# Small VectorE chains as separate steps in the three-operand form, gates asked sequence by sequence, and a new order of all engines, in a retention and mixture-of-experts kernel

### What does this kernel compute?

```python
xn = _layernorm(x)
out = x + attn(xn) + ffn(xn)

def block(h, p):                       # four times, one after the other
    k, q, v = split(h @ wkqv)
    r = tril(q @ k.T / sqrt(d)) / row_norm
    r = (r / clip(abs(r.sum(-1)), 1)) @ v
    a, gate = split(r @ w1 + b1)
    m = groupnorm(a * silu(gate) @ w2 + b2)   # mean and variance over a whole sequence
    y = m + h
    f = gelu(y @ wf1 + bf1) @ wf2 + bf2
    return layernorm(f + y)

logits = xn @ Wg.T                     # eight experts, the two best, softmax of the two
ffn = sum_e cw_e * (xn @ We_e.T + be_e)
```

### Which lines change?

1. Four small VectorE instructions that were `tensor_scalar` or `tensor_tensor` become `scalar_tensor_tensor` with a second tensor: a new tile of zeros (128 x 4) in in_v, ln_v and ln_off, and in_r broadcast over 128 columns in the normalisation of the input. ln_mr now holds the negated product, and ln_off adds one to it.
2. Chains that were one step on VectorE become several steps of the list: norm_aggr gives up norm_veps, norm_offsets gives up norm_terms, group_means and group_parts give up their third instructions as group_means_rest and group_parts_rest.
3. ask_gate does one sequence at a time (eight calls); set_logits copies two sequences at a time (four calls, as before).
4. The order and the offsets of the steps on TensorE, ScalarE, VectorE and GpSimd are new, and so are most of the assignments of PSUM banks, with the waits that belong to them. keep_busy runs 14, 7, 2 and 5 times where it ran 12, 4, 1 and 3 times.

The order of TensorE's steps after: attend_rest(n-8), mix_a(n-9), score(n-7), mix_gate(n-9), group_mean(n-10), turn_v(n-14), back_b(n-12), ask_experts_a(n-12), group_var(n-10), back_a(n-12), feed_a(n-11), ask_experts_b(n-12), turn_z(n-12), feed_b(n-11), attend_first(n-7), gram(n-5), turn_o(n-8), attend_second(n-7), project(n-6), route_bias(n-12, every fourth), mix_out(n-9).

VectorE after: norm_veps(n-18), add_biases(n-18, every fourth), group_stats(n-15), past_third(n-11), group_aggr(n-15), denominators(n-13), group_means(n-15), divide_first(n-13), group_means_rest(n-15), divide_second(n-13), mask(n-12), scale_last(n-40), norm_terms(n-18), group_dev(n-15), group_parts(n-15), norm_offsets(n-18), group_parts_rest(n-15), gate(n-14), add_experts(n-19), group_veps(n-15), add_result(n-41), gate_more(n-14), set_z(n-17), group_scale(n-15), weigh_a(n-17), group_coef(n-15), weigh_b(n-17), norm_stats(n-17), past_first(n-10), set_y(n-15), past_second(n-10), norm_aggr(n-17), rest_of_ot(n-13).

GpSimd after: sum_to_one(n-20), scale_last(n-20), sum_to_four(n-19), norm_factor(n-19), rest_of_y(n-17), sum_to_two(n-19), group_factor(n-16), add_result(n-20). ScalarE after: set_v(n-16), set_gelu_a(n-14), set_hg(n-13), set_gelu_b(n-14), round_ot(n-11), set_gt(n-9), round_y(n-13), set_a_in(n-11), set_tanh(n-11), set_vt(n-16).

The core of the diff (the four lists of steps are given above in words; of them only parts stand here):

```diff
+        zeros = sb("zeros", P, C)
...
-        G_BANK = banks[0]
+        G_BANK = banks[7]
         GRAM_BANK = banks[2]
-        SCORE_BANK = banks[7]
+        SCORE_BANK = banks[2]
         OT_BANK = banks[4]
         MIX_A_BANK = banks[4]
         MIX_G_BANK = banks[3]
         MIXED_BANK = banks[6]
-        GN_BANK = banks[2]
-        FEED_B_BANK = banks[3]
-        FEED_A_BANK = banks[3]
-        BACK_BANK = banks[4]
+        GN_BANK = banks[4]
+        FEED_B_BANK = banks[7]
+        FEED_A_BANK = banks[1]
+        BACK_BANK = banks[0]
         Z_BANK = banks[5]
-        V_BANK = banks[0]
+        V_BANK = banks[7]
         EXPERT_A_BANK = banks[2]
-        EXPERT_B_BANK = banks[7]
-        BIAS_BANK = banks[1]
+        EXPERT_B_BANK = banks[4]
+        BIAS_BANK = banks[3]
...
-            def ask_gate(j, bank, sequences):
-                pe.wait_ge(xt_set, sequences[-1] + 1)
-                for k in sequences:
-                    for c in range(C):
-                        i = k * C + c
-                        mm = pe.matmul(bank[:, i * E:(i + 1) * E], vt[:, k, c * P:(c + 1) * P], gate_w[:, :],
-                                       start=True, stop=True)
+            def ask_gate(k, bank):
+                pe.wait_ge(xt_set, k + 1)
+                for c in range(C):
+                    i = k * C + c
+                    mm = pe.matmul(bank[:, i * E:(i + 1) * E], vt[:, k, c * P:(c + 1) * P], gate_w[:, :],
+                                   start=True, stop=True)
                 mm.then_inc(logits_done, 1)
...
-                vacated(n, (prod_b, 6), (scores_set, 1), at=((1, kqv_shifted, 1), (3, expert_set, 2), (4, xt_set, 8), (8, kqv_t_set, 4),))
+                vacated(n, (past_set, -1), (prod_a, 6))
...
-            def set_logits(j, bank, sequences):
-                act.wait_ge(logits_done, j + 1)
-                of = slice(sequences[0] * C, (sequences[-1] + 1) * C)
+            def set_logits(j, bank):
+                act.wait_ge(logits_done, 2 * j + 2)
+                of = slice(2 * j * C, (2 * j + 2) * C)
...
-                dve.tensor_scalar(in_v[:, k, :], in_mv[:, k, :, 1], EPS, None, ALU.add).then_inc(in_var, 1)
+                dve.scalar_tensor_tensor(in_v[:, k, :], in_mv[:, k, :, 1], EPS, zeros[:, :], ALU.add, ALU.add).then_inc(in_var, 1)
...
-                    last = dve.tensor_scalar(va[:, k, c, 0:D], x_in[:, k, c, :], in_mv[:, k, c, 0:1],
-                                             in_r[:, k, c:c + 1], ALU.subtract, ALU.mult)
+                    last = dve.scalar_tensor_tensor(va[:, k, c, 0:D], x_in[:, k, c, :], in_mv[:, k, c, 0:1],
+                                                    in_r[:, k, c:c + 1].to_broadcast((P, D)), ALU.subtract, ALU.mult)
...
+
+            def group_means_rest(n):
                 dve.wait_ge(gn_m_rounded, n + 1)
                 dve.wait_ge(gn_means, n + 1)
...
+
+            def group_parts_rest(n):
                 dve.wait_ge(gn_p_rounded, n + 1)
                 dve.wait_ge(gn_parts, n + 1)
...
+
+            def norm_veps(n):
                 dve.wait_ge(ln_aggr, n + 1)
-                dve.tensor_scalar(ln_v[:, n % 2, :], ln_mv[:, n % 2, :, 1], EPS, None, ALU.add).then_inc(ln_veps, 1)
+                dve.scalar_tensor_tensor(ln_v[:, n % 2, :], ln_mv[:, n % 2, :, 1], EPS, zeros[:, :], ALU.add, ALU.add).then_inc(ln_veps, 1)
+
+            def norm_terms(n):
+                i = n % 2
+                dve.wait_ge(ln_rstd, n + 1)
+                dve.scalar_tensor_tensor(ln_mr[:, i, :], ln_mv[:, i, :, 0], -1.0, ln_r[:, i, :], ALU.mult, ALU.mult).then_inc(ln_mr_set, 1)
 
             def norm_offsets(n):
                 i = n % 2
-                dve.wait_ge(ln_rstd, n + 1)
-                dve.tensor_tensor(ln_mr[:, i, :], ln_mv[:, i, :, 0], ln_r[:, i, :], ALU.mult).then_inc(ln_mr_set, 1)
                 dve.wait_ge(ln_mr_set, n + 1)
                 read(dve, n, v_set, 2)
-                dve.tensor_scalar(ln_off[:, i, :], ln_mr[:, i, :], -1.0, 1.0, ALU.mult, ALU.add).then_inc(ln_off_set, 1)
+                dve.scalar_tensor_tensor(ln_off[:, i, :], ln_mr[:, i, :], 1.0, zeros[:, :], ALU.add, ALU.add).then_inc(ln_off_set, 1)
...
+                if n == 8:
+                    shift_x(0)
+                if n == 10:
+                    split_biases()
```

More of the change, by code:

```diff
@@ L503, in slot @@
             def slot(n):
[L504 to L515 removed]
+                step(attend_rest, n - 8)
@@ new lines, in slot @@
+                if n == 8:
+                    pe.wait_ge(xt_set, 5)
+                    shift_weights(1, banks[3])
+                if n == 5:
+                    turn_in(2, banks[0])
+                step(mix_a, n - 9)
+                step(score, n - 7)
+                step(mix_gate, n - 9)
+                step(group_mean, n - 10)
+                if n == 11:
+                    pe.wait_ge(xt_set, 8)
+                    turn_kqv(2, banks[5])
+                if n == 10:
+                    pe.wait_ge(b_set, 2)
+                    ask_gate(4, banks[5])
@@ new lines, in slot @@
+                if n == 10:
+                    pe.wait_ge(b_set, 2)
+                    ask_gate(5, banks[5])
+                step(back_b, n - 12)
+                step(ask_experts_a, n - 12)
+                step(group_var, n - 10)
+                step(back_a, n - 12)
+                if n == 6:
+                    turn_in(3, banks[4])
+                if n == 0:
+                    turn_in(1, banks[6])
+                if n == 11:
+                    pe.wait_ge(o_set, 4)
+                    ask_gate(7, banks[1])
@@ L797, in _ @@
+                step(set_tanh, n - 11)
+                if n == 11:
+                    set_xt(6, banks[7])
+                step(set_vt, n - 16, 0, LAST)
+            for n in range(ITEMS + 16):
                 slot(n)
@@ new lines, in slot @@
+                step(norm_terms, n - 18)
+                step(group_dev, n - 15)
+                step(group_parts, n - 15)
+                step(norm_offsets, n - 18)
+                if n == 12:
+                    read_in(6)
+                if n == 17:
+                    rest_of_b(2, banks[5])
+                step(group_parts_rest, n - 15)
+                if n == 17:
+                    rest_of_experts(1, banks[7])
+                step(gate, n - 14)
+                step(add_experts, n - 19)
@@ new lines, in slot @@
+                step(group_veps, n - 15)
+                step(add_result, n - 41, LAST + ON_POOL)
+                if n == 13:
+                    normalise_in(6)
+                if n == 17:
+                    rest_of_route(0, banks[1])
+                step(gate_more, n - 14)
+                step(set_z, n - 17)
+                if n == 17:
+                    shift_kqv(3, banks[7])
+                step(group_scale, n - 15)
+                if n == 7:
+                    read_in(4)
+                step(weigh_a, n - 17)
@@ new lines, in slot @@
+                step(group_coef, n - 15)
+                step(weigh_b, n - 17)
+                if n == 17:
+                    rest_of_route(1, banks[3])
+                if n == 16:
+                    choose_two()
+                if n == 12:
+                    normalise_in(5)
+                step(norm_stats, n - 17)
+                step(past_first, n - 10)
+                step(set_y, n - 15)
+                step(past_second, n - 10)
+                step(norm_aggr, n - 17)
+                if n == 15:
+                    rest_of_experts(0, banks[3])
@@ L1189, in _ @@
+                step(rest_of_ot, n - 13)
+                if n == 16:
+                    set_route()
+            for n in range(ITEMS + 41):
                 slot(n)
@@ new lines, in slot @@
+                if n == 22:
+                    shift_x(1)
+                if n == 14:
+                    rest_of_xn(3)
+                if n == 19:
+                    round_xn(5)
+                step(scale_last, n - 20, LAST, LAST + ON_POOL)
+                if n == 21:
+                    rest_of_xn(5)
+                if n == 13:
+                    in_factor(7)
+                if n == 1:
+                    in_factor(3)
+                if n == 4:
+                    round_xn(1)
@@ new lines, in slot @@
+                if n == 34:
+                    shift_x(6)
+                if n == 22:
+                    round_xn(6)
+                step(sum_to_four, n - 19)
+                step(norm_factor, n - 19)
+                step(rest_of_y, n - 17)
+                if n == 13:
+                    round_xn(3)
+                if n == 35:
+                    rest_of_f1(3)
+                if n == 3:
+                    round_xn(0)
+                if n == 4:
+                    in_factor(5)
+                if n == 6:
+                    rest_of_xn(0)
@@ new lines, in slot @@
+                step(sum_to_two, n - 19)
+                if n == 19:
+                    rest_of_xn(4)
+                if n == 2:
+                    in_factor(4)
```

(10 more changed lines are left out.)

516 lines of the change are left out of this document (202 added, 314 removed).

### What did one profiled run look like?

How to read it: one execution, slowest core, us unless ns; L and a number is a source line. 1 busy time by engine, 2 the same in 40 slices (tenths; PEclk the granted TensorE clock), 3 DMA queues, 4 the chain that set the end, 5 groups by cost and what they waited for, 6 DMA issues and landing times.

```text
span 459.3 us, 8302 instructions
## 1 busy us (share of the span) xinstructions
PE 433.4 (94%) x2340; PEld 326.3 (71%) x2340; DVE 426.8 (93%) x1466; ACT 242.4 (53%) x449; POOL 221.4 (48%) x249
## 2 busy tenths in 40 slices
PE   7898999999999999999999999999999999998780
PEld 7777876777777777777777778777777777764440
DVE  6999899999999999999999999999999999999775
ACT  2234466555556655655655554665565565555431
POOL 3573212645545445544344534444344534667793
PEclk9899989999999999999999999999999999999887
DMA  8900000000000000000000000000000000001002
GB/s 234 255 1 1 3 0 0 2 0 2 2 1 2 0 1 1 1 3 0 0 2 1 1 1 1 2 0 2 1 1 1 1 2 0 1 24 47 24 23 69
DMA packets 13500, 8.23 MB, mean 18 GB/s; under 512 B 608, under 2 KB 13456, under 8 KB 13456
## 3 DMA queue, kind: packets, MB, share of 16 engines
q1 hardware_dynamic: 13376, 7.68, 5.8%
q10 hardware_dynamic: 80, 0.02, 0.0%
HBM read 5.60 MB, written 2.10 MB: 17 GB/s over the span
## 4 chain that ended last, share of the span: by engine, by line
PE 63%; DVE 22%; issue 6%; SPq 5%; POOL 3%; ACT 1%; DMA 1%; DVEq 0%; ACTq 0%; POOLq 0%
PE bank L268 7%; PE bank L272 7%; PE bank L269 7%; PE pair L330 5%; PE bank L347 4%; PE bank L437 4%; PE pair L353 4%; PE bank L403 4%; PE bank L441 4%; PE bank L337 4%; PE pair L355 3%; PE bank L379 2%; PE bank L276 2%; DVE prod L1057 2%; PE pair L276 2%
## 5 line engine op out<-in xcount | busy, mean ns | idle before, releaser
L1261 POOL TENSOR_TENSOR sum_four<-prod 128x512 f32<-128x512 f32 x32 | 41.0, 1280 | 64.8 <-DVE prod L1057 45.7
L1221 POOL TENSOR_TENSOR gn_r<-gn_v,minus_half 128x1 f32<-128x1 f32 x32 | 17.6, 548 | 112.0 <-DVE gn_v L999 112.0
L709 ACT ACTIVATE va<-bank,ln_off,ln_r 128x128 f32<-128x128 f32 x128 | 48.2, 459 | 31.2 <-DVE ln_off L1049 31.1
L1245 POOL TENSOR_TENSOR y_part<-y,y_part 128x512 fp32r<-128x512 f32 x32 | 40.6, 1270 | 35.1 <-ACT y_part L683 34.9
L353 PEld LDWEIGHTS pair<-va,scores 128*128 128x128 f32 x256 | 43.3, 191 | 17.1 <-issue 14.3
L353 PE MATMUL pair<-va,scores 128*128 128x129 f32 x256 | 49.2, 274 | 0.0
L659 ACT ACTIVATE a_in<-bank,params 128x512 f32<-128x512 f32 x32 | 22.0, 689 | 50.8 <-PE bank L272 50.8
L1057 DVE TENSOR_TENSOR prod<-bank,route 128x512 f32<-128x512 f32 x64 | 42.0, 682 | 0.7 <-PE bank L272 0.7
L683 ACT CAST y_part<-y 128x512 fp32r<-128x512 f32 x32 | 19.8, 618 | 42.0 <-PE bank L272 37.1
L355 PE MATMUL pair<-past,gt 128*128 128x129 f32 x192 | 37.1, 275 | 0.0
L268 PE MATMUL bank<-expert_w,xn 128*128 128x512 f32 x64 | 36.5, 570 | 0.0
(11 more groups left out here) (173 smaller groups left out, 1242.3 us busy)
## 6 DMA issues: line engine op xcount, KB each, us to landing
x_in<-in_L_attn_x_dram SPq DMA_DIRECT2D x8, 256.0 KB, 5.4
out_dram<-x_in SPq DMA_DIRECT2D x8, 256.0 KB, 2.4
wf<-in_L_attn_Wf_dram SPq DMA_DIRECT2D x2, 512.0 KB, 6.6
kqv<-in_L_attn_Wkqv_dram SPq DMA_DIRECT2D x1, 576.0 KB, 6.2
gelu<-in_L_ffn_We_dram SPq DMA_DIRECT2D x1, 512.0 KB, 8.3
wm<-in_L_attn_Wm_dram SPq DMA_DIRECT2D x1, 384.0 KB, 6.5
wm<-in_L_attn_Wm_dram SPq DMA_DIRECT2D x1, 256.0 KB, 4.7
zt<-in_L_ffn_be_dram SPq DMA_DIRECT2D x16, 4.0 KB
```

The lines of the kernel that those rows point to most:

```text
L709: last = act.activation(va[:, n % NB, c, 0:D], Z_BANK[:, c * P:(c + 1) * P], ACT.Identity, bias=ln_off[:, i, c:c + 1], scale=ln_r[:, i, c: ...
L1245: pool.tensor_tensor(y_part[:, 1, :], y[:, n % 2, :], y_part[:, 0, :].bitcast(F32), ALU.subtract).then_inc(y_rest, 1)
L1261: pool.tensor_tensor(sum_four[:, :, :], prod[:, 0:4, :], prod[:, 4:8, :], ALU.add).then_inc(four_set, 1)
```

### What were the times without the change?

| | |
|---|---|
| median of 3 runs | 460.93 us (459.84 to 461.45) |
| profiled execution, its own time | 461.07 us |
| its span, first to last instruction | 459.3 us |
| granted TensorE clock, mean | 0.978 of full speed |
| TensorE matmul, busy | 433.4 us, 94% |
| VectorE, busy | 426.8 us, 93% |
| ScalarE, busy | 242.4 us, 53% |
| GpSimd, busy | 221.4 us, 48% |
| DMA | 8.23 MB, the inputs nearly all in the first 23 us |

### What was predicted before the run?

The prediction took TensorE to bound the middle, VectorE close behind, with idle time to win only at the ends. Its terms: 461.1 - 3.4 (end) - 1.2 (phase) = 456.5 us, range 450 to 464.

### Did it help?

New time over old: 0.9891, so faster.

| | before | changed |
|---|---|---|
| median of the runs | 460.38 us (459.83 to 461.45, 4 runs) | 455.15 us (454.30 to 456.19, 4 runs) |
| ratio, with its 95% interval | | 0.9891 (0.9863 to 0.9919) |
| profiled execution, its own time | 461.07 us | 455.3 us |
| its span | 459.3 us | 453.5 us |

The three landmarks of the prediction cut the difference of the spans, -5.8 us, into parts. The view is the order of time, on TensorE (group_var, L414, of items 3 and 27) and on VectorE (set_z, now L1039, of items 25 and 31); the columns are start, length, instruction, and the idle time before it with what ended it.

The account below looks back on a forecast made before the run.

Parts of the forecast that it names:

- The form: In ln_v, ln_off, in_v and the input normalisation: the three-operand form alone costs nothing; waits behind GpSimd remain possible.
- ln_v's wait: VectorE, middle slots: ln_v's 1.07 us wait for GpSimd's y_part goes; VectorE's share falls from 97% to about 89%.
- The middle: 24 slots from group_var of item 3 to item 27: TensorE has no hole, so change 0, bounds +-2.4 us.
- The end: From set_z of item 25 to the span's end: 70.7 us becomes 67.3, so -3.4 us.
- The phase: Where the end stretch begins: set_z of item 25 comes 1.2 us earlier, as feed_b and project now follow it.
- The head: Work before the first group_var: same items in both orders, change 0, bounds -4 and +5 us.
- Rival C: VectorE's new order, from mix_out through group_stats and set_z to turn_z, sets the slot: 463.5 us, chance 0.15.

Follow-up runs that it names:

- e1: The kernel before with the three-operand forms alone, in the old order; 460.20 us, ratio 1.0001.
- a1: The changed kernel with the old instruction forms back, in the new order; 454.50 us, ratio 0.9856.
- a2: The changed kernel with norm_veps back right behind norm_aggr(n-17), no separate step; 453.35 us, ratio 0.9841.
- e3: The kernel before with norm_veps taken out of norm_aggr and placed behind past_third; 457.66 us, ratio 0.9931.
- e4: The kernel before with group_parts ahead of gate on VectorE, ln_v's wait untouched; 458.72 us, ratio 0.9964.
- e5: The kernel before with both moves: norm_veps behind past_third and group_parts ahead of gate; 455.37 us, ratio 0.9877.
- a3: The changed kernel with group_parts_rest moved behind gate, so gn_p's third instruction is late again; 460.42 us, ratio 0.9998.
- a0_again: The changed kernel measured and profiled once more, nothing altered; 456.15 us, ratio 0.9892 to the kernel before.
- e2: The kernel before without ln_v, GpSimd's power reading the variance itself (1e-5 left out); 456.87 us, ratio 0.9916.
- a5: The changed kernel with keep_busy back at its old 12, 4, 1 and 3 runs; 456.82 us, ratio 0.9908.

### Why the prediction came out as it did

- **The form costs nothing and frees nothing.** Right: e1 1.0001, a1. The long ln_mr and ln_off rows are those that the prediction expected, though ln_mr takes up to 1.25 us rather than 0.7.
- **ln_v's wait goes.** Right in place and size: 151 ns in the median. VectorE's share in the middle went to 91%, not 89%. That it is the moment and not the separate step which does it was shown by a2.
- **The middle is worth 0.** This step failed, in the prediction's words "They lie under TensorE's work in the middle: worth 0 there" and "I find no hole in them". It measured -3.0, a little outside its own bounds of 2.4. The hole is some 0.1 us at group_var. The starts were summed to the 12.36 of the slot, and the 0.99 us from L441 to L268 were not held against the 0.86 that L441 takes; nor was the wait list read, in which all 32 weight loads wait for gn_p. e3 and e4 close it from two sides in the old order (0.89 and 0.88 us from L441 to L268), each with 0.09 us a slot in the mean, and do not add up (e5 has 12.38), because both do the same thing: bring gn_p earlier. a3 shows that a late gn_p costs time in the new order too, mostly in five slots. The last 0.05 us of the median slot between e5 and the changed kernel belong to the new order of TensorE or to waits too small to read; this was not taken apart.
- **The end, -3.4.** Measured -3.3, but the close agreement is in part luck. The prediction has no term for the clock, and the kernel before has a fall of the clock between items 28 and 29 that the first profile of the changed kernel lacks. a0_again, the same kernel with such a fall, measures -1.6. So the listing's own -3.4 is not confirmed: the shorter waits and slots gave between 1.6 and 3.3, and whether the new order makes the fall rarer is not shown (four of six profiles of the old order have it, two of eight of the new). For ln_v's wait the best figure is e2's, 1.5, with a fall on both sides; e3's 2.5 and e5's 2.9 have one before only.
- **The phase, -1.2.** Mis-sized: from group_var of 27 to set_z of 25 it is -0.5. The prediction's own listing of the new slot has group_var at 5.3 and set_z at 6.5, 1.2 us apart where the old order had 1.68, which is these -0.5. No landmark shows the other 0.7.
- **The head, 0.** +1.0 in this profile. Over all profiles group_var of item 3 comes at 86.5 to 88.7 us in six kernels of the old order (mean 87.4) and at 86.7 to 89.4 in eight of the new (mean 88.4). The granted clock falls to about 0.6 of full speed in this part for some microseconds in each of the two profiles compared here, at 20 to 24 and 60 to 64 us before, at 16 to 20, 36 to 40 and 60 to 64 after, and not at the same places; 1.0 is hardly more than this scatter. The two profiles with the fewest such stretches before item 3, e1_form with none and a2_merged with one at 56 to 64 us, both have group_var at 86.69, so no cost of the new order in the head is shown. What the filler costs stays open as well (a5). One blocked group of normalisations (2.55 us) remains where there were two. 
- **Rival C.** It did not come. VectorE now waits for mix_out (11.7 us in 26 slots); TensorE waits for set_y's result ahead of mix_out in four slots only, all in the head and the end (3.1 us). Of its conditions one did occur: GpSimd's power starts behind gate_more, which has two SBUF inputs, and takes 0.38 us longer, under the cover that the prediction named, set_z.

So the sum came out nearly right, -4.6 for -5.8, by errors that cancel: a middle that was 3.0 too high, a phase and a head that were together 1.7 too low, and an end that agrees only with the clock's help. That the forecast lies within 0.3% of the measured time is luck; that the kernel would be faster by some us is not, as ln_v's wait was found in the rows.

What the experiments show is that two moves in the old order are enough for the whole gain (e5). What they leave open is what the new order of TensorE, the banks and the gates do one by one. In the medians nothing is left for them (455.37 in e5, 456.15 beside it); in the middle they may have the 0.05 us a slot by which e5 is longer.

### What carries over to other kernels?

An engine that is busy to 40.00 of 40 us can still have a hole in each round: read the waits of its weight loads and the distance from the matmul ahead of a small one to the matmul behind it, and ask for each late small result whether its load is over when the matmul ahead is. Place a small VectorE instruction by what GpSimd is reading when it starts; its form does not matter, but an operand in PSUM in place of one in SBUF does. And before a whole order is rewritten, try the one or two moves that the wait list names: here they gave the same 1.1 to 1.2%. And take two profiles of the same kernel before a short stretch is credited to a change: here 1.6 us of the end came and went with the granted clock.

### What was not expected of the hardware?

- A 2-column fp32r matmul whose operand arrives with the end of the work ahead holds TensorE for 0.22 us, by the working above; with its weight load done before, 0.10 us in the changed kernel. The busy time of TensorE is 40.00 of 40 us in both.
- The waits between VectorE and GpSimd go both ways. The instruction that comes second is the one held: GpSimd's power on 128x1 took 549 ns in the median before and 927 behind gate_more. The Trainium skill, "SBUF — State Buffer", section "Who interferes with whom", has it that the order of issue decides who blocks; the trace agrees: ln_v, second, took 1.25 us behind y_part, and the power, second, took the 927 ns.
- The same scalar_tensor_tensor takes 1.23 us or 0.17 us beside a running y_part, by whether its first tensor lies in SBUF or in PSUM.
